# Mamba-2 block with squared-ReLU FFN: decay rows sent ahead of the y stores, x.D of GpSimd and one finish moved

**Profile.** One profiled execution on the slowest core, in us unless ns is written; L12 is line 12 of the kernel. 1 busy time (PEld: TensorE's weight loads), 2 busy tenths in 40 slices (PEclk: granted clock), 3 DMA queues, 4 the chain that ended last, 5 costly groups with the idle time before them and its releaser, 6 DMA issues. The chain is left out here.

```text
span 3241.5 us, 56996 instructions
## 1 busy us (share of the span) xinstructions
PE 3008.8 (93%) x20892; PEld 2543.4 (78%) x20892; DVE 2227.2 (69%) x4141; ACT 1720.3 (53%) x3518; POOL 221.3 (7%) x260
## 2 busy tenths in 40 slices
PE   8988989889898898898866999999999999999999
PEld 7777777777777777777635888988888888888888
DVE  7887888878878888788766555555555555555554
ACT  6676766767667667676662323433342333233333
POOL 0101011010110110101100000000000000000000
PEclk9999999999999999999977999999999999999999
DMA  3223132231321313313242211221221122112210
GB/s 120 83 94 117 59 117 86 90 117 59 117 102 74 117 66 109 115 61 117 77 174 91 79 46 71 78 78 42 74 78 63 56 74 78 52 64 78 78 42 24
DMA packets 82280, 268.71 MB, mean 83 GB/s; under 512 B 10624, under 2 KB 12032, under 8 KB 73488
## 3 DMA queue, kind: packets, MB, share of 16 engines
q1 hardware_dynamic: 82208, 267.85, 22.7%
HBM read 183.42 MB, written 84.41 MB: 83 GB/s over the span
## 5 line engine op out<-in xcount | busy, mean ns | idle before, releaser
L1444 PE MATMUL q<-x2T_hi,fc 128*128 128x256 f32 x2048 | 519.5, 287 | 0.0
L1445 PE MATMUL q<-x2T_lo,fc 128*128 128x256 f32 x2048 | 508.5, 281 | 0.0
L871 DVE SCALAR_TENSOR_TENSOR acc<-raw,cw,acc 128x256 f32<-128x256 f32 x960 | 392.2, 476 | 109.6 <-ACT acc L670 109.4
L708 ACT ACTIVATE e_buf<-e_buf,cum 128x128 f32<-128x128 f32 x1024 | 325.6, 395 | 251.0 <-DMA e_buf<-acs_dram 251.0
L115 PE MATMUL ps_x<-xnT_hi,w_hi 128*128 128x256 f32 x1280 | 415.2, 324 | 6.1 <-DVE xnT_lo L815 4.5
L1456 PE MATMUL q<-proj,r_hi 128*128 128x512 f32 x1024 | 408.4, 399 | 0.0
L1456 PE MATMUL q<-proj,r_lo 128*128 128x512 f32 x1024 | 403.6, 394 | 0.0
L1445 PEld LDWEIGHTS q<-x2T_lo,fc 128*128 128x128 f32 x2048 | 388.6, 190 | 0.0
L1444 PEld LDWEIGHTS q<-x2T_hi,fc 128*128 128x128 f32 x2048 | 388.4, 190 | 0.0
L115 PE MATMUL ps_x<-xnT_lo,w_hi 128*128 128x256 f32 x1280 | 375.7, 293 | 0.0
L115 PE MATMUL ps_x<-xnT_hi,w_lo 128*128 128x256 f32 x1280 | 374.8, 293 | 0.0
(11 more groups left out here) (188 smaller groups left out, 6337.5 us busy)
## 6 DMA issues: line engine op xcount, KB each, us to landing
e_buf<-acs_dram SPq DMA_DIRECT2D x64, 1024.0 KB, 6.7
gate_in_dram<-zs SPq DMA_DIRECT2D x32, 1024.0 KB, 11.0
gated_dram<-y SPq DMA_DIRECT2D x64, 512.0 KB, 3.0
y_in<-gated_dram SPq DMA_DIRECT2D x32, 1024.0 KB, 6.1
z_in<-gate_in_dram SPq DMA_DIRECT2D x32, 1024.0 KB, 7.9
x_in<-x_dram SPq DMA_DIRECT2D x32, 512.0 KB, 9.0
x<-x_dram SPq DMA_DIRECT2D x32, 512.0 KB, 3.6
out_dram<-o_buf SPq DMA_DIRECT2D x64, 256.0 KB, 2.0
```

The source lines that it names most:

```text
L708: ins = act.activation(e_buf[:, c, q, h, :], e_buf[:, c, q, h, :], ACT.Relu, bias=cum[:, u.b, 0, c, head:head + 1], scale=-1.0)
L871: dve.scalar_tensor_tensor(acc[:, m, :], raw[:, m, tap:tap + TOK], cw[:, m, tap:tap + 1], acc[:, m, :], ALU.mult, ALU.add).then_inc(conv_s ...
L1444: pe.matmul(dst, w, xnT_hi[:, k, :], start=(k == 0), stop=False)
L1445: pe.matmul(dst, w, xnT_lo[:, k, :], start=False, stop=False)
```

**Starting point.**

| what | value |
|---|---|
| time, median of 3 | 3246.34 us |
| time of the profiled execution | 3243.32 us, its span 3241.5 us |
| busy over the span: PE, DVE, ACT, POOL | 93%, 69%, 53%, 7% |
| stretch 298.80 to 799.00 us (ten units) | PE 449.14, DVE 411.32, ACT 352.23, POOL 48.85 us busy; granted PE clock 0.95 |
| waits from 300 to 1500 us (24 units): ACT `decay_exp` for the DMA into `e_buf` | 191.4 us in 24 waits |
| the same: DVE convolution for ACT `acc` | 84.3 us in 24 waits |
| the same: PE L520 (`intra`) for DVE `e_buf` | 50.7 us in 24 waits |
| the same: PE L505 (`new_state`) for DVE `y` | 39.0 us in 24 waits |
| the same: PE L520 (`intra`) for DVE `y` | 30.6 us in 24 waits |
| L377 on POOL (x.D), from 300 to 1500 us | 48 times, 1906 ns each |
| `e_buf` loads, 300 to 1500 us, issue to landing | 4.2 / 6.2 / 8.1 us (least, median, most) |

**Reference program.**

```python
x = x + attn(layernorm(x), ...)
x = x + ffn(layernorm(x), ...)

# attn: 16 heads of 64, state 128, chunks of 128 tokens
zxbcdt = u @ in_proj_w.T                 # z (1024), xBC (1280), dt (16)
xBC = silu(conv_b + causal conv of 4 taps over xBC)
dt = softplus(dt_raw + dt_bias);  A = -exp(A_log)
a = dt * A;  A_cs = cumsum(a) in the chunk
Lmat = exp(A_cs[i] - A_cs[j]) for j <= i, else 0
y  = (C.B * Lmat * dt) @ x                     # inside the chunk
y += C @ state_before * exp(A_cs)              # from the chunks before
state = state * exp(A_cs[last]) + (dt * exp(A_cs[last] - A_cs) * x)^T B
y = (y + x * D) * silu(z)
y = y * rsqrt(mean(y*y) + eps) * norm_w
return y @ out_proj_w.T

# ffn
h = bitlinear(x, w_fc) + gate * (x @ v.T @ fast_b.T @ u.T)
return bitlinear(relu(h)**2, w_proj)
```

**Change tried.** On SyncE the rows of the next unit are written and spread before the first y store of the unit, not after it. On GpSimd the root of the layer norm variance comes first in the step; x.D of chunk 0 now also waits until the convolution of the next unit has saved its history, and x.D of chunk 1 until the second mask of chunk 1. On VectorE `statistics` and `dt_bias` change places, and `finish` of chunk 0 moves from behind `add_state(u, 1, 0)` to a place ahead of `cum_copy`. The computation is the same.

```diff
                 def step(u):            # SyncE
                     load(u.ahead(2))
                     store_z(u)
+                    spread_rows(u.ahead(1))
                     store(u, 0)
-                    spread_rows(u.ahead(1))
                     store(u, 1)
...
                 def step(u):            # GpSimd
+                    n = u.ahead(1)
+                    ln_root(u.ahead(2))
                     for c in range(CH):
-                        if c == 1:
-                            ln_root(u.ahead(2))
                         if c == 0:
                             wait(pool, x_tok_ready, u, PAIRS)
-
+                            if n.exists():
+                                wait(pool, hist_done, n, 2)
+                        else:
+                            wait(pool, s_ready, u, CH * G2)
                         wait(pool, y_ready, u, c)
                         pool.tensor_tensor(
...
                     add_state(u, 0, 0)  # VectorE
                     if more:
+                        statistics(n.ahead(1))
                         dt_bias(n)
-                        statistics(n.ahead(1))
                     next_conv(4)
...
                     from_state(u, 1, 0)
                     from_state(u, 1, 1)
+                    finish(u, 0)
                     if more:
                         cum_copy(n)
                         for c in range(CH):
...
                     add_intra(u, 1, 0)
                     decay_state(u, 1)
                     add_state(u, 1, 0)
-                    finish(u, 0)
                     add_intra(u, 1, 1)
                     add_state(u, 1, 1)
                     finish(u, 1)
```

**Effect.** Run time went down by 4.6%.

The changed kernel takes 3094.87 us, the median of 4 runs (3092.07 to 3098.94), against 3245.81 us for the kernel before on the same chip: a ratio of 0.9536, 95% interval 0.9519 to 0.9552, 151 us less. The forecast was 3072 us (174 us less), with a range of 3030 to 3130. The profiled execution took 3092.43 us, its span is 3090.6 us.

What follows compares the result with a forecast made beforehand. The prediction took TensorE (PE) as the bound, with gaps begun by a late transfer. Closing gaps (4.1 us), a higher clock (1 to 1.5) and x.D's relief summed to about 5.6 us in 31 steps: 174 us, so 3072 us, range 3030 to 3130.

Steps and rivals of the forecast that it cites:

- The transfer is where TensorE's gaps begin, and both close: First phase: decay rows sent ahead of the y store leave about 8 us sooner; TensorE's 2.41 and 1.73 us gaps close.
- TensorE's clock would rise: After the gaps TensorE runs at a lower granted clock, 0.95 on average; closing them gives another 1 to 1.5 us a unit.
- The order on the queue makes the gain, and the finish only fills a wait: Rows ahead of the store remove nearly 8 us of ScalarE waiting; finish before cum copy fills VectorE's 2.16 us wait for TensorE.
- The new places of x.D free 1.7 us on VectorE and give back about 1: xdt of chunk 0 falls from 2.95 to 1.22 us; x.D of chunk 1 meeting the state's decay costs about 1 us.
- the ways to lose: VectorE becomes the bound: early finish delays rows, x.D stalls decay and normalisation, net 1.5 us more a unit, 3290 us; slower 0.02.
- VectorE still fits below TensorE: In a first-phase unit VectorE, 41 us busy, stays below TensorE, which is busy 45 of about 50 us.
- TensorE pace the convolution on VectorE: Once the broadcast lands about 8 us sooner, VectorE's convolution is paced by TensorE's projections; no separate size given.
- 5.6 us a unit: Sum of the terms in the first phase: about 5.6 us off a unit of 50, in 31 steps, 174 us.

**Why the prediction was right, and which terms of it were not.**

The main cause of the 151 us: SyncE, which starts the transfers of its queue in order, held the decay rows of the next unit behind a y store, and that store waited for an addition of x.D (the finish) which VectorE made only at the end of its unit. ScalarE then idled about 8 us a unit for the broadcast of the rows, VectorE for ScalarE, and TensorE 2.41 and 1.73 us for VectorE. Two changes, each made alone, take the wait out: with the rows sent ahead of the store and nothing else changed the kernel took 3124.79 us, 121.6 us less, and with the finish moved ahead of the row copy and nothing else changed it took 3061.76 us, 183 us less. In both, ScalarE's 191.4 us of waiting for the broadcast (24 units) are gone. With x.D moved alone they stay (186.7 us), and the kernel took 3255.57 us against 3244.83. So of the 151 us the rows are worth about 122, the finish's new place about 61 more (183 in all), and the new places of x.D take some 32 away.

Point by point:

- *The transfer is where TensorE's gaps begin, and both close.* Right. The two waits of 4.1 us a unit are gone from the timeline. The forecast that TensorE's clock would rise with that was right too: its mean granted clock between 298.8 and 799 us rose from 0.95 to 0.99 of the full 2.4 GHz. In the kernel before, TensorE's matmuls of 256 columns began 0.21 us apart for about 1 us behind the two gaps (729.01 to 730.08 us), and 0.12 us apart from then on; two of 512 columns took 2.08 us together right behind the second gap, and 1.13 us in the changed kernel, where the gap is gone.
- *The order on the queue makes the gain, and the finish only fills a wait.* This step was wrong, though the sum didn't depend on it. In the changed kernel the finish is done before the rows are copied, so the store holds up nothing wherever it stands: with the store put ahead of the rows again the kernel took 3095.29 us, the same as with the whole change. And the finish does more than fill VectorE's wait for TensorE: it leaves VectorE's tail shorter by 1.13 us and lets GpSimd start x.D of chunk 1 earlier, which ends a wait of 0.82 us. The step of 44.41 us with the finish alone against 46.37 us with the order alone differs by as much, 1.96 us.
- *The new places of x.D free 1.7 us on VectorE and give back about 1.* This term was mis-sized, and its sign was wrong. x.D left xdt (2.95 to 1.22 us, 1.73 us less), but now meets the normalisation (0.99 to 2.05 us) and the state's decay (1.22 to 2.62 us): 2.46 us more. The prediction had the decay at about 1 us and named the normalisation only among the ways to lose. With all of the change but the order on the queue the kernel took 3095.29 us, with the finish alone 3061.76: the new places of x.D (with GpSimd's root for the layer norm ahead of them, and with statistics and the dt bias in the other order) cost 33.5 us (32 when each time is taken against the kernel before as measured beside it).
- *VectorE still fits below TensorE.* Only half right, and this is why the stalls cost time. VectorE, busy for about 41.5 of the 45.4 us, sets the pace of TensorE at two points. One stood before: the product inside the chunk waits for the addition of its last result to y, 1.28 us a unit before and 1.06 after. The other is new: C.B of the next unit waits 1.38 us for the state, which waits for the stalled decay. Nor does TensorE pace the convolution on VectorE, as forecast: after a wait of 0.54 us VectorE's rows follow each other without a gap to the end of the convolution. Where x.D is taken off the decay alone, by a start without the wait for the mask, that wait goes and the kernel takes 3044.82 us, 50 us less than the changed kernel.
- *5.6 us a unit.* It was 4.61 us (50.02 to 45.41), and 151 us in place of 174. The terms of the sum are the two gaps (4.1) and the clock (1 to 1.5), which make 5.1 to 5.6; the 0.7 us that x.D was to leave to VectorE is not in it. By TensorE's rows, its idle time fell by 2.6 us a unit (5.1 to 2.5): the two gaps, 3.7 on average over 24 units, and 0.2 of the wait for y went, and the new wait of 1.4 at C.B came. Its busy time fell by 2.0 us (44.9 to 42.9), with as many matmuls a unit, about what the clock gives (44.9 x 0.95 / 0.99 is 43.1). So less idle time went than forecast, mostly since x.D opened a new gap, and the clock gave more; that the two errors partly cancel is luck.

The kernels with the early finish fall in line by the stall that x.D puts on VectorE (the one with the store put back is as the changed kernel). The third column is how long TensorE waits for VectorE, for y and for the state, on average over the waits from 300 to 1500 us:

| x.D in a kernel with the early finish | stall of VectorE a unit, us | TensorE's waits for VectorE a unit, us | step, us | time, us |
|---|---|---|---|---|
| cut to 16 columns (left out of nearly all of the output) | none | 0.69 | 43.49 | 3031.48 |
| chunk 0 beside the normalisation, chunk 1 before the mask | 1.06 | 1.07 | 43.86 | 3044.82 |
| chunk 0 beside xdt, as before the change | 1.73 | 1.61 | 44.41 | 3061.76 |
| the changed kernel | 2.46 | 1.06 + 1.38 | 45.41 | 3094.87 |

The first us of stall costs 0.37 us of the step, the last 0.73 us cost 1.00. The places differ, so this is no law. But the step without TensorE's waits for VectorE is 42.8 us in the first three kernels and 43.0 in the changed one: a stall costs what it adds to these waits. So VectorE's stalls count once the broadcast is off the path. With the broadcast in the way, in the run with x.D moved alone, 1.73 us less of xdt only made VectorE wait longer for ScalarE (5.21 us, against 3.58 us in the kernel before).

The Trainium skill's page "SBUF — State Buffer", section "Who interferes with whom", states that a VectorE instruction with two SBUF inputs contends with a GpSimd instruction that reads SBUF, as its second input comes through a shared read port. The traces agree with that: xdt and the decay read two SBUF tensors and took 2.95 and 2.62 us beside x.D against 1.22 alone, while the addition of `intra` to y, which reads one of its inputs from PSUM, took 0.69 us beside x.D and 0.68 alone. The same section lists `tensor_scalar` among the operations that can take the shared ports too, when their operands meet certain conditions; the normalisation is one, and took 2.05 us for its two instructions in place of 0.99.

Still open: about 8 of the 151 us lie outside the 31 steps and were not traced further. The other order of statistics and the dt bias, and GpSimd's root ahead of x.D, were run only together with the new places of x.D.

**What to carry to other kernels.**

Before reordering a queue, ask what the transfer in front is waiting for: an early release of that one may do the same and shorten its producer's tail too. Where two changes remove the same wait, their gains don't add, and only running each alone shows which one pays. An operation on GpSimd is to be placed by the whole of its length: when it outlasts the VectorE row that it was meant to run beside, the next row pays for the rest.

**What the runs showed of the hardware.**

Three VectorE rows that met x.D on GpSimd lost somewhat less than what was left of x.D when they began: in the kernel before, xdt began 0.04 us into 1.91 us of x.D and lost 1.73 us; in the changed kernel the decay began with 1.54 us left and lost 1.40, and the normalisation with 1.30 us left and lost 1.06. x.D itself kept its 1.90 us in all three. The row of x.D beside xdt, in the kernel before:

```profile
712.47 1.91 POOL L377 TENSOR_TENSOR xd<-x_tok,d_b 128x1024 f32<-128x1024 f32 x1 [1.34 <-DVE y L949]
```

The other way round was not expected. GpSimd's tiny root addition (128x2) took 0.26 us in the kernels where it began 0.25 us into the last convolution of the unit (the kernel before, and that with the finish alone), and 2.61 us in the changed kernel, where it began 0.10 us before that convolution and ended with it. First the kernel before, then the changed one:

```profile
737.47 2.44 DVE L871 SCALAR_TENSOR_TENSOR acc<-raw,cw,acc 128x256 f32<-128x256 f32 x6
737.72 0.26 POOL L131 TENSOR_TENSOR rstd<-mv,eps_t 128x2 f32<-128x2 f32 x1 [23.34 <-DVE mv L797]
...
719.01 2.45 DVE L874 SCALAR_TENSOR_TENSOR acc<-raw,cw,acc 128x256 f32<-128x256 f32 x6
...
718.91 2.61 POOL L131 TENSOR_TENSOR rstd<-mv,eps_t 128x2 f32<-128x2 f32 x1 [24.40 <-DVE mv L800]
```

It is over before the normalisation needs it, but x.D of chunk 0 starts behind it, at 722.28. Why the early start is the slow one was not tested.
